# Laying out an expert's slots over the partitions first in a mixture-of-experts kernel

## The edit

In `slots_x`, slot s of an expert was at partition s // 3, third s % 3, of the loaded buffer. Now it is at partition s % 128, third s // 128. The load's shape follows: a partition's three rows are no longer neighbours in DRAM. The clearing of the slots, the routing's writes to them, and the code of the other engines are as before.

```diff
-        x_view = core.slots_x.rearrange("(e p j) d -> p e (j d)", p=P, j=CT)
+        x_view = core.slots_x.rearrange("(e j p) d -> p e j d", p=P, j=CT)
...
             def load_x(e, par):
-                sp.dma_start(x[par][:, :, :].rearrange("p j d -> p (j d)"), x_view[:, e, :]).then_inc(x_in[par], 16)
+                sp.dma_start(x[par][:, :, :], x_view[:, bass.ds(e, 1), :, :].rearrange("p a j d -> p (a j) d")).then_inc(x_in[par], 16)
```

## The program it belongs to

```python
C = CAP_FACTOR * ((A + E - 1) // E)          # 2 * (2048*6/64) = 384 slots per expert
order = jnp.argsort(flat_e)
se = flat_e[order]; st = order // TOP_K; sw = flat_w[order]
pos = jnp.arange(A) - offsets[se]            # place of a token within its expert
valid = pos < C
buf = zeros((E, C, D)).at[se, pos_c].add(where(valid, x[st], 0))
g = einsum('ecd,efd->ecf', buf, w_gate)
u = einsum('ecd,efd->ecf', buf, w_up)
eo = einsum('ecf,edf->ecd', silu(g) * u, w_down)
gathered = eo[se, pos_c] * (sw * valid)[:, None]
y = zeros_like(x).at[st].add(gathered)
```

## Where the time went without the edit

| | |
|---|---|
| time, median of 3 runs | 2752.18 us (2747.77 to 2755.88) |
| the profiled execution: time, span | 2757.16 us, 2755.4 us |
| TensorE matmuls busy | 2365.6 us, 86% |
| VectorE / ScalarE / GpSimd busy | 1892.6 / 1619.6 / 1307.4 us |
| granted clock of TensorE, mean | 0.911 |
| three additions per expert, first pass | 192, 306.0 us busy |
| three additions per expert, second pass | 192, 303.6 us busy |

### One profiled run, no edit

One profiled execution on the slowest core, in us unless ns is written; L12 is line 12 of the kernel. 1 busy time (PEld: TensorE's weight loads), 2 busy tenths in 40 slices (PEclk: granted clock), 3 DMA queues, 4 the chain that ended last, 5 costly groups with the idle time before them and its releaser, 6 DMA issues. The chain is left out here.

```text
span 2755.4 us, 53212 instructions
## 1 busy us (share of the span) xinstructions
PE 2365.6 (86%) x17192; PEld 2048.6 (74%) x17192; DVE 1892.6 (69%) x3680; ACT 1619.6 (59%) x3145; POOL 1307.4 (47%) x1189
## 2 busy tenths in 40 slices
PE   6977669776999995489999999999999774999994
PEld 5865458644999995478888887888788542999994
DVE  5555546463788886568876885888588462888885
ACT  4325434252788884167765775777577352788884
POOL 0010000067578886155553553555355076678785
PEclk9985579787999998699999999999999887999997
DMA  8523100222788886191000000000000023788786
GB/s 319 186 42 59 38 1 1 62 94 105 200 207 201 203 207 153 35 393 39 0 1 0 0 1 1 0 0 1 1 0 0 19 93 116 200 209 201 199 209 170
DMA packets 195801, 273.24 MB, mean 99 GB/s; under 512 B 52288, under 2 KB 138112, under 8 KB 195584
## 3 DMA queue, kind: packets, MB, share of 16 engines
q1 hardware_dynamic: 131200, 221.18, 25.9%
q0 software_dynamic: 64512, 50.96, 9.5%
HBM read 153.22 MB, written 139.59 MB: 106 GB/s over the span
## 5 line engine op out<-in xcount | busy, mean ns | idle before, releaser
L2135 DVE TENSOR_REDUCE att_bias<-low 128x1 f32<-128x1024 f32 x256 | 312.0, 1219 | 179.7 <-PE low L1921 179.6
L2062 ACT CAST att_turned_hi<-high 128x512 fp32r<-128x512 f32 x512 | 275.3, 589 | 254.8 <-PE high L1931 247.0
L1407 POOL DMA_INDIRECT moe_a_sum<-moe_a_e_y,moe_a_e_row x192 | 306.0, 1594 | 92.7 <-issue 67.4
L1407 POOL DMA_INDIRECT moe_b_sum<-moe_b_e_y,moe_b_e_row x192 | 303.6, 1581 | 93.4 <-issue 70.5
L2176 DVE TENSOR_TENSOR att_turned_lo<-high,att_turned_hi 128x512 fp32r<-128x512 f32 x512 | 326.7, 679 | 1.7 <-ACT att_turned_hi L2062 1.7
L2105 POOL TENSOR_TENSOR att_raw<-att_raw,att_cos 128x512 f32<-128x512 f32 x64 | 81.9, 1280 | 483.9 <-ACT att_raw L2037 483.9
L2041 ACT ACTIVATE att_probs<-low,att_bias 128x1024 f32<-128x1024 f32 x256 | 288.7, 1128 | 16.7 <-DVE att_bias L2135 16.7
L1931 PE MATMUL high<-ident,att_probs 128*128 128x128 f32 x2048 | 266.9, 273 | 0.1
L1931 PEld LDWEIGHTS high<-ident,att_probs 128*128 128x128 f32 x2048 | 237.5, 141 | 38.0 <-issue 0.8
L1942 PE MATMUL high<-att_turned_hi,mla_latent 128*128 128x512 f32 x512 | 217.5, 425 | 1.1 <-DVE att_turned_lo L2176 1.1
L1921 PE MATMUL low<-mla_keys_hi,att_query_hi 128*128 128x512 f32 x512 | 206.7, 404 | 10.0 <-POOL att_query_lo L2109 5.3
(11 more groups left out here) (445 smaller groups left out, 6878.2 us busy)
## 6 DMA issues: line engine op xcount, KB each, us to landing
slots_x<-zero SPq DMA_DIRECT2D x128, 390.0 KB, 5.3
moe_a_e_x<-slots_x SPq DMA_DIRECT2D x64, 390.0 KB, 4.5
moe_b_e_x<-slots_x SPq DMA_DIRECT2D x64, 390.0 KB, 4.7
moe_a_e_w<-in_l_gate_up SPq DMA_DIRECT2D x64, 368.0 KB
moe_b_e_w<-in_l_gate_up SPq DMA_DIRECT2D x64, 368.0 KB, 4.9
moe_a_e_rows<-in_l_down SPq DMA_DIRECT2D x64, 128.0 KB
moe_b_e_rows<-in_l_down SPq DMA_DIRECT2D x64, 128.0 KB
moe_a_e_rows<-in_l_down SPq DMA_DIRECT2D x128, 48.0 KB
```

Of the source, the lines that this page charges most:

```text
L1407: pool.indirect_dma_start(out=core.sums[name][par], out_offset=bass.IndirectOffsetOnAxis(ap=row[par][:, j:j + 1], axis=0), in_=y[par][:, j ...
L2062: act.copy(turned_hi[par][:, 4 * q:4 * q + 4, j * P:(j + 1) * P], B[4 + q][:, :].rearrange("p (c k) -> p c k", k=P)).then_inc(hi_done[q], 1)
L2135: dve.tensor_reduce(bias[:, j % 2:j % 2 + 1], core.scores[j % 2][:, :], AX, ALU.max, negate=True).then_inc(bias_done, 1)
```

## Measured

About level: a run takes 0.35% less time than it did.

| | before | after |
|---|---|---|
| time, median of 11 runs | 2752.45 us (2747.77 to 2756.84) | 2742.47 us (2738.89 to 2749.80) |
| ratio, 95% interval | | 0.9965 [0.9955, 0.9975] |
| the profiled execution's span | 2755.4 us | 2737.8 us |
| GpSimd busy | 1307.4 us | 1325.2 us |

The kernel is faster by 0.35%, about 10 us. The prediction had 2755 us, 3 us slower; the time lies in its range of 2738 to 2800 us, but the kernel moved the other way. The spans differ by more, because in the profiled execution after the change the first expert pass began 5.8 us earlier (682.9 against 688.7 us); nothing before that point was changed.

The account below looks back on a forecast made before the run. The prediction took TensorE to bound the two expert passes. About 7 us lost to late loads against 4 us won by the third addition's sooner landing gave 2755 us, range 2738 to 2800.

Parts of the forecast that it names:

- TensorE sets the pace: In the two passes over 64 experts, TensorE was taken as the bound, one expert per 5.77 us, its matmuls and transposes unchanged.
- The price of the smaller pieces: Expert's slot load: 384 pieces of 1,040 bytes, 0.5 to 1.5 us more per engine; likeliest about 7 us lost over both passes.
- The sooner landing of the third addition: End of each expert: nearly empty third addition frees its output buffer sooner, winning 2 us per pass, 4 us in all.
- The rival: Expert additions, stated for a follow-up: spreading filled slots over partitions brings the gain, 2742 us, ratio 0.9965; no chance given.
- The cost of an addition on GpSimd: GpSimd's three additions per expert: same cost each however the 128 slots are filled, median 1547 ns, no time off GpSimd.

## Afterwards

### Why the prediction was wrong

The prediction said 2755 us, 3 us slower: a load in pieces three times smaller would lose 7 us, the sooner landing of a nearly empty third addition would win 4. The time fell by 10 us, to 2742.47 (ratio 0.9965 [0.9955, 0.9975]). The direction was missed because both terms of that sum had the wrong size: the loss was nothing, and the gain more than twice what was taken.

**TensorE sets the pace: right.** In the second pass its step is 5.76 us per expert wherever it doesn't wait, before as after. The busy time of TensorE in 320 us (2360 to 2680) was 313.54 us before. After the change it was 319.19, and with four output buffers 320.00, so 6.46 us were idle before in that stretch, and nothing else was to be had there. The lines (stretch, its length, TensorE, its weight loads, VectorE, ScalarE, GpSimd, granted clock, DMA share, GB/s) are of the kernel before, the changed one, and the one before with four buffers:

```profile
2360.00:2680.00 320.00, 313.54 (x2118) 305.85 (x2118) 275.30 (x489) 263.79 (x544) 256.67 (x164) 1.00 0.81 204
```

```profile
2360.00:2680.00 320.00, 319.19 (x2156) 311.40 (x2155) 280.38 (x498) 268.39 (x552) 269.08 (x166) 1.00 0.82 208
```

```profile
2360.00:2680.00 320.00, 320.00 (x2167) 313.00 (x2167) 281.36 (x499) 270.16 (x557) 267.51 (x166) 1.00 0.84 209
```

**The price of the smaller pieces: this step failed, 7 us were taken and none were paid.** It took the average of 54 to 95 ns per packet, over packets from 4 to 3,120 bytes, for the price of a packet of 3,120 as well as of one of 1,040, so that three times the packets cost three times as much. The trace has the durations by size: 178 ns on average for 3,120 bytes before, 60 for 1,040 after, three of which are 180. A load takes about 23 us of the engines' time either way, not 12 before and 21 to 36 after. The share of the ordinary queue was 56.9% before and after, with 28,724 and 41,892 packets in 300 us. The load alone in pieces, with the slots where they had been, took 2753.96 us against 2754.17 (ratio 1.0001). The Trainium skill's page "DMA: Bandwidth & Descriptors", under "Specifications", puts the smallest transfer that runs at line rate at 512 bytes; the trace agrees, as far as pieces of 1,040 bytes go as fast per byte as those of 3,120.

**The sooner landing of the third addition: right in kind, too small in size.** The prediction took 2 us per pass, 4 in all, since most of ScalarE's wait of 13.4 us for the output buffers would be hidden behind TensorE. It was not hidden: TensorE paid 9.2 us of it in four waits of the second pass, of which some 1.8 us are left at the end of the pass even with four output buffers. The waits are few and long: where an addition held GpSimd for 2.1 to 2.3 us instead of 1.55, the last addition of that expert could land late, the output buffer came free late, and TensorE waited 1.6 to 2.4 us at a time. An average over 64 experts hides this; the list of TensorE's waits, which has the longest one beside the total, shows it. With the change the last landing came 1.2 us sooner (7.4 instead of 8.6 us from the first issue), ScalarE's wait fell from 13.4 to 7.1 us, and those four waits of TensorE to 3.5 us in three, one of them for VectorE.

**The main cause** of the 10 us is that wait for an output buffer: the change shortens it, since the last of the three additions lands sooner. In the profiled executions the two passes together became 7.7 us shorter between the first and the last transposes, and 3.3 us shorter after the last transposes; the second part was not tested by itself. Two kernels show the cause from both sides. The changed kernel with its three additions issued in reverse, the full one last, took 2761.60 us against 2754.17 (1.0029 [1.0016, 1.0041]): the same load and the same rows, ScalarE's wait for the buffers is back at 14.0 us, and the gain is gone. The kernel before with four output buffers instead of two took 2744.35 us against 2753.90 (0.9960 [0.9946, 0.9975]): without the change, and the gain is there. With both, the kernel took 2738.45 us (0.9946 [0.9932, 0.9960]), where the two gains added up would give about 0.9925. The rival, that spreading the filled slots over the partitions brings the gain, failed: with the same 64 rows per addition on every second partition the kernel took 2752.80 us against 2754.17 (0.9998 [0.9986, 1.0010]).

The average landing alone doesn't tell the time. On every second partition the last landing came 0.6 us sooner than before (8.0 us after the first issue), and nothing was gained; with four output buffers it came 1.2 us later (9.8 us), and the gain was there. What goes with the time is how long ScalarE waited for a buffer in the second pass: 13.4 us before, 11.8 on every second partition, 14.0 with the change and the full addition last, 7.1 with the change, nothing with four buffers; in the first pass it was 14.2, 12.0, 13.7, 7.8 us and nothing.

**The cost of an addition on GpSimd: nearly right.** The median stayed (1547 and 1548 ns), but the mean rose from 1581 to 1626 ns, since the addition behind the full one often took some 1.75 us. The kernel gained all the same while the full one came first. With the full one last GpSimd was busy for 319.3 us in the second pass instead of 303.6, and the kernel was 7 us slower than before though its last additions landed 0.3 us sooner (8.3 us after the first issue). How much of those 7 us is pace and how much landing stays open.

### What to carry to other kernels

Where several DMAs must all land before a buffer comes free, it is the last one's landing that frees it: let the heavy one go first and the light one last (here 2742 us against 2762 the other way round), or give the buffer another copy (2744 us against 2754). Read the longest wait beside the total: an engine that is busy for 98% may lose the rest in a handful of stalls, and what releases them a little sooner can then shorten the kernel. Price DMA packets by their own size, not by the average of a queue.

### What the runs showed of the hardware

- Pieces of 1,040 and of 3,120 bytes cost the ordinary queue the same per byte (60 and 178 ns on average): 41,892 packets for 51.53 MB in 300 us were busy for 56.9%, as were 28,724 for 51.46 MB.
- An indirect addition that meets nearly no filled slot still takes GpSimd 1.55 us, and some 2 us more to land: 3.6 us on average from the issue of an expert's last addition to the last landing, against 4.8 with about 64 filled slots.
- The load landed in 4.7 us before and in 3.4 after, though its pieces alone made it 5.1; with filled rows on every second partition the load of an expert's gate and up weights landed in 4.2 us instead of 5.0, as it did with the change. With the changed kernel's three additions in reverse, the load landed in 4.1 us. So the places of the filled rows, and the order of the additions, go with how soon other transfers land; by what means is not shown.
- Before the change an addition of about 2.27 us came every 19 experts (numbers 20, 39 and 58 of both passes). After it, only one of that length came in the second pass, and none in the first; with four output buffers none was longer than 2.14 us. What makes an addition long is left open.
